# Last row group of a 2048 x 2048 matrix: rows split in place and turned by DMA in place of TensorE

## The edit

For the last group (S = 3) TensorE turns nothing. ScalarE scales the natural rows into float16 halves of 1024 columns (`last_high`, with the row sums as an accumulation), VectorE writes the low parts over the natural rows (`last_low`), and SyncE issues sixteen transposing DMAs of 128 x 1024 float16, in two runs of eight, into at_hi and at_lo. The high parts pass through four slots that lie in `sa`, the buffer of the block pairs, so the loads of the first two pairs wait for the transposes. The column sums of the last group are taken afterwards: blocks 0 to 4 by ScalarE (`act_columns`, one sum for each part), blocks 5 to 15 by VectorE (`last_columns`). Some moments, loads and a GpSimd instruction are put elsewhere in their engine's order.

```diff
 SyncE
+            def transpose_last(*ns):
+                for n in ns:
+                    j, h = n // 2, n % 2
+                    k, c = slice(h * H, (h + 1) * H), slice((NZD + j) * P, (NZD + j + 1) * P)
+                    sp.wait_ge(nh_done, n + 1)
+                    sp.dma_start_transpose(at_hi[:, k, c], sa_h[:, n % J, :]).then_inc(tr_hi[n], 16)
+                    sp.wait_ge(nl_done, n + 1)
+                    sp.dma_start_transpose(at_lo[:, k, c], nat_l[:, j, h, 0, :]).then_inc(tr_lo[n], 16)
...
-            load_pair(0)
-            load_pair(1)
             load_x(5)
             load_x(6)
             load_half(3, 0)
             load_x(7)
             load_half(3, 1)
             load_x(8)
-            for m in range(9, NZD + 1):
-                load_x(m)
+            transpose_last(0, 1, 2, 3)
+            load_x(9)
+            transpose_last(4, 5, 6, 7)
+            load_x(10)
+            load_x(11)
+            load_x(12)
+            load_pair(0)
+            load_pair(1)
 GpSimd
             for m in range(NB):
                 rstd(m, False)
+                z_low(m)
+                store(m)
                 if m == NZD - 1:
                     pool.wait_ge(dg_step, 12)
                     nc.gpsimd.tensor_tensor(dpow[:, :], degm[:, :], nhalf[:, :], ALU.pow).then_inc(dg_pow, 1)
-                z_low(m)
-                store(m)
 ScalarE
+            def last_high(*ns):
+                for n in ns:
+                    j, h = n // 2, n % 2
+                    act.wait_ge(sc_done, NS)
+                    act.wait_ge(ld_nat[j][h], 16 * NS)
+                    if n >= J:
+                        act.wait_ge(tr_hi[n - J], 16)
+                        act.wait_ge(nl_done, n - J + 1)
+                    nc.scalar.activation(sa_h[:, n % J, :], nat[:, j, h * (N // 2):(h + 1) * (N // 2)], ACT.Copy,
+                                         scale=s_a[:, NS - 1:NS], accum_out=rowsum[:, NZD + j, h:h + 1]).then_inc(nh_done, 1)
+            def act_columns(*ks):
...
+                        nc.scalar.activation(dump[:, 0:F], a[:, k, (NS - 1) * F:], ACT.Copy,
+                                             accum_out=s[:, k, NS - 1:NS]).then_inc(ls_done, 1)
...
-            for j in range(J):
-                sum_rows(3, j, 0)
-            sum_rows(3, 0, 1)
-            sum_rows(3, 1, 1)
             x1_out(6)
-            sum_rows(3, 2, 1)
-            sum_rows(3, 3, 1)
-            at_high(3, 0, 1, 2, 3, 4, 5, 6)
+            last_high(0, 1, 2, 3, 4, 5, 6, 7)
             x1_out(7)
-            at_high(3, 7, 8, 9, 10)
             x1_out(8)
-            at_high(3, 11, 12, 13, 14)
             x1_out(9)
-            at_high(3, 15)
+            act_columns(*range(OWN))          # OWN = 5
             x1_out(10)
 VectorE
+            def last_low(*ns):
...
+            def last_columns(*ks):
+                for k in ks:
+                    if k in (OWN, H):
+                        for n in range(k // H, 2 * J, 2):
+                            dve.wait_ge(tr_hi[n], 16)
+                            dve.wait_ge(tr_lo[n], 16)
+                    if k > OWN:
+                        dve.wait_ge(cs_done, k - OWN)
+                    nc.vector.tensor_tensor_reduce(bb[:, 1, 0, 0, :], at_hi[:, k, (NS - 1) * F:], at_lo[:, k, (NS - 1) * F:],
+                                                   1.0, 0.0, ALU.add, ALU.add, colsum[:, k, NS - 1:NS]).then_inc(cs_done, 1)
...
             moments(9)
-            at_low(3, 9, 10, 11)
-            dve.wait_ge(rs_done, 2 * NB)
+            dve.wait_ge(nh_done, 2 * J)
+            nc.vector.tensor_scalar(rowsum[:, NZD:NB, :], rowsum[:, NZD:NB, :], inv_a[:, NS - 1:NS], None,
+                                    ALU.mult).then_inc(rs_scaled, 1)
+            moments(10)
+            dve.wait_ge(rs_done, 2 * NZD)
+            dve.wait_ge(rs_scaled, 1)
             nc.vector.scalar_tensor_tensor(out=deg[:, :], in0=rowsum[:, :, 0], scalar=1.0, in1=rowsum[:, :, 1],
                                            op0=ALU.mult, op1=ALU.add).then_inc(dg_step, 1)
-            for S in range(NS - 1):
-                at_low(3, 12 + S)
+            last_columns(*range(OWN, H))
+            moments(11)
+            last_columns(*range(H, NB))
+            dve.wait_ge(ls_done, 2 * OWN)
+            dve.wait_ge(cs_done, NB - OWN)
+            nc.vector.tensor_tensor(colsum[:, :, :], colsum[:, :, :], lowsum[:, :, :], ALU.add).then_inc(cs_sum, 1)
+            dve.wait_ge(cs_sum, 1)
+            for S in range(NS):
                 degree_term(S)
-            at_low(3, 15)
-            degree_term(NS - 1)
-            moments(10)
 ...
-            moments(11)
             add(0)
             add(1)
 TensorE
-            group(2, places([12, 17, 25, 28, 30, 33, 35, 37, 40, 42, 44, 46, 48, 50, 52, 54]))
+            group(2, {divmod(23, NB): 0})     # the spread of the maximum alone
             group(3, {})                      # row block j waits for tr_hi, tr_lo of n = 2j and 2j + 1
```

More of the change, by code:

```diff
@@ L33, in build @@
     H = NB // 2
+    OWN = 5
     LOADS = [(0, 1), (1, 1), (2, 2), (4, 4), (8, 4), (12, 4)]
@@ L82, in build @@
         colsum = sb("colsum", [P, NB, NS], F32)
+        lowsum = sb("lowsum", [P, NB, NS], F32)
         deg = sb("deg", [P, NB], F32)
@@ L104, in build @@
             "p (k t f) -> p k t f", k=J, t=2)
+        sa_h = sa[:, :, :, :].rearrange("p n k f -> p (n k f)").bitcast(F16).rearrange("p (s c) -> p s c", s=J)
+        nat_l = nat[:, :, :].rearrange("p j n -> p (j n)").bitcast(F16).rearrange("p (j h t c) -> p j h t c", j=J, h=2, t=2)
         xr = at_hi[:, :, N // 2:N].bitcast(F32)
@@ L160, in build @@
         rs_done = sem("rs_done")
+        nh_done = sem("nh_done")
+        nl_done = sem("nl_done")
+        tr_hi = [sem(f"tr_hi{s}") for s in range(2 * J)]
+        tr_lo = [sem(f"tr_lo{s}") for s in range(2 * J)]
+        rs_scaled = sem("rs_scaled")
+        cs_done = sem("cs_done")
+        ls_done = sem("ls_done")
+        cs_sum = sem("cs_sum")
         x2_ready = sem("x2_ready")
@@ L235, in load_z @@
             def load_z(k):
-                sp.wait_ge(tb_ready, NS * NB)
-                sp.wait_ge(rs_done, NS * 2 * J)
+                for h in range(2):
+                    sp.wait_ge(tr_lo[k // J * 2 + h], 16)
                 sp.wait_ge(st_z[k % 2], 16 * (k // 2) + 16)
@@ L245, in load_pair @@
                 else:
-                    sp.wait_ge(s1_ready, NB)
+                    for s in range(2 * J):
+                        if s % J // 2 == n:
+                            sp.wait_ge(tr_hi[s], 16)
+                    sp.wait_ge(nl_done, 2 * J)
                 G, p = n // H, n % H
@@ L325, in _ @@
             nc.gpsimd.memset(colsum[:, :, :], 0.0).then_inc(consts, 1)
+            nc.gpsimd.memset(lowsum[:, :, :], 0.0).then_inc(consts, 1)
             nc.gpsimd.memset(rowsum[:, :, :], 0.0).then_inc(consts, 1)
@@ L331, in _ @@
             pool.wait_ge(w_step, 4)
-            pool.wait_ge(consts, 4)
+            pool.wait_ge(consts, 5)
             nc.gpsimd.tensor_tensor(wst[:, 6:7], wst[:, 5:6], nhalf[:, 0:1], ALU.pow).then_inc(w_tot, 1)
@@ L429, in at_high @@
                                          scale=s_a[:, S:S + 1], accum_out=colsum[:, k, S:S + 1]).then_inc(ah_done, 1)
+            def last_high(*ns):
[10 more added lines that the diff above has]
+                for k in ks:
+                    if k == 0:
+                        for n in range(0, 2 * J, 2):
+                            act.wait_ge(tr_hi[n], 16)
+                            act.wait_ge(tr_lo[n], 16)
+                    act.wait_ge(rs_done, 2 * NZD)
+                    for t, (a, s) in enumerate(((at_hi, colsum), (at_lo, lowsum))):
+                        if 2 * k + t > 0:
+                            act.wait_ge(ls_done, 2 * k + t)
+                        nc.scalar.activation(dump[:, 0:F], a[:, k, (NS - 1) * F:], ACT.Copy,
+                                             accum_out=s[:, k, NS - 1:NS]).then_inc(ls_done, 1)
             def normalise(m):
@@ L447, in x1_out @@
                 if m >= NZD:
-                    act.wait_ge(tb_ready, NS * NB)
+                    for s in range(2 * J):
+                        act.wait_ge(tr_lo[s], 16)
                 elif m >= 2:
@@ L483, in _ @@
                 act.dma_start(par[0:1, i:i + 1], a.rearrange("(a b) -> a b", a=1)).then_inc(ld_par, 16)
-            act.wait_ge(consts, 4)
+            act.wait_ge(consts, 5)
             nc.scalar.activation(wst[:, 4:5], nhalf[:, 0:1], ACT.Copy)
@@ L679, in at_low @@
                                                    op0=ALU.mult, op1=ALU.subtract).then_inc(at_done, 1)
+            def last_low(*ns):
+                for n in ns:
+                    j, h = n // 2, n % 2
+                    dve.wait_ge(nh_done, n + 1)
+                    nc.vector.scalar_tensor_tensor(out=nat_l[:, j, h, 0, :], in0=nat[:, j, h * (N // 2):(h + 1) * (N // 2)],
```

(30 more changed lines are left out.)

## The program it belongs to

```python
# block 1: a quantised graph layer
x = _layernorm(x + (adj / sf) @ quantised_relu(quantised(x) @ quantised(weight)) * scales)

# block 2: a normalised symmetric adjacency, applied to x and then adj to that
def adjacent_mat(adj):
    adj = adj + jnp.eye(adj.shape[0], dtype=adj.dtype)
    deg = jnp.sum(adj, axis=1)
    dinv = jnp.where(deg > 0, deg ** (-0.5), 0.0).astype(adj.dtype)
    return dinv[:, None] * adj * dinv[None, :]
b = adjacent_mat((A_c + A_c.T) * 0.5)      # A_c is the same adj
y = Coefficient2 @ b                       # Coefficient2 is adj
y = y @ x
x = _layernorm(x + y)
```

## The kernel as it stood

| | before |
|---|---|
| time, median of 3 | 530.55 us |
| the profiled execution | 530.59 us, span 528.5 us |
| granted TensorE clock | 0.998 of full |
| PE busy | 519.6 us (98%), 2618 matmuls |
| PE weight loads busy | 273.0 us (52%) |
| VectorE busy | 313.5 us (59%) |
| ScalarE busy | 195.1 us (37%) |
| GpSimd busy | 96.9 us (18%) |
| DMA | 63.34 MB, mean 120 GB/s |

### Profiler output for the unedited kernel

One profiled execution on the slowest core, in us unless ns is written; L12 is line 12 of the kernel. 1 busy time (PEld: TensorE's weight loads), 2 busy tenths in 40 slices (PEclk: granted clock), 3 DMA queues, 4 the chain that ended last, 5 costly groups with the idle time before them and its releaser, 6 DMA issues.

```text
span 528.5 us, 6722 instructions
## 1 busy us (share of the span) xinstructions
PE 519.6 (98%) x2618; PEld 273.0 (52%) x2618; DVE 313.5 (59%) x469; ACT 195.1 (37%) x361; POOL 96.9 (18%) x185
## 2 busy tenths in 40 slices
PE   8999999999999999999999999999999999999996
PEld 7688656455564444444444444444444444444444
DVE  5897788987798555889879979831031211111122
ACT  3688767888773233233233233311011010010000
POOL 2554000544256463000000000000011100010001
PEclk9999999999999999999999999999999999999999
DMA  8900545958436633323323233303022111112111
GB/s 291 404 22 1 182 176 164 307 189 292 184 120 232 211 134 120 103 100 117 116 84 120 87 113 98 102 0 120 0 81 79 41 64 57 40 41 79 41 40 40
DMA packets 27240, 63.34 MB, mean 120 GB/s; under 512 B 2633, under 2 KB 2889, under 8 KB 27081
## 3 DMA queue, kind: packets, MB, share of 16 engines
q1 hardware_dynamic: 24816, 55.45, 30.9%
q0 software_dynamic: 2240, 7.34, 3.6%
q10 hardware_dynamic: 152, 0.13, 0.1%
HBM read 50.33 MB, written 11.53 MB: 117 GB/s over the span
## 4 chain that ended last, share of the span: by engine, by line
PE 60%; DVE 0%; POOLq 0%; DVEq 0%; issue 0%; POOL 0%
PE ps L1084 31%; PE ps L1061 28%; DVE bb L729 0%; POOLq L49 0%; DVE x1t L891 0%; DVE lnb L881 0%; DVEq L49 0%; DVE bst L884 0%; DVE mv L886 0%; POOL rv L387 0%
## 5 line engine op out<-in xcount | busy, mean ns | idle before, releaser
L1061 PE MATMUL ps<-nat,bb 128*128 128x512 f16 x768 | 166.1, 379 | 0.1
L1061 PEld LDWEIGHTS ps<-nat,bb 128*128 128x128 f16 x768 | 75.0, 98 | 91.0 <-DVE bb L729 0.6
L697 DVE SCALAR_TENSOR_TENSOR lnb<-ps,c,lnb 128x512 f32<-128x512 f32 x31 | 23.2, 747 | 130.5 <-PE ps L1084 130.3
L991 PE MATMUL ps<-q_u,at_hi 128*128 128x512 f16 x256 | 97.0, 379 | 0.0
L991 PE MATMUL ps<-q_u,at_lo 128*128 128x512 f16 x256 | 97.0, 379 | 0.0
L440 ACT ACTIVATE x1t<-lnb,rv 128x512 f32<-128x512 f32 x31 | 25.2, 811 | 173.3 <-POOL rv L360 173.3
L472 ACT ACTIVATE bb<-sa,dk 128x512 f16<-128x512 f32 x64 | 43.9, 716 | 101.9 <-DVE sa L713 57.0
L1084 PE MATMUL ps<-nat,at_hi 128*128 128x512 f16 (+2 forms) x272 | 76.7, 366 | 0.0
L1084 PE MATMUL ps<-q_u,at_hi 128*128 128x512 f16 (+2 forms) x272 | 76.7, 366 | 0.0
L729 DVE SCALAR_TENSOR_TENSOR bb<-sa,dk,bb 128x512 f16<-128x512 f32 x64 | 47.1, 763 | 31.5 <-ACT bb L472 31.2
L353 POOL TENSOR_TENSOR rv<-mv,cst 128x1 f32<-128x1 f32 x15 | 2.9, 190 | 291.1 <-DVE mv L702 291.1
(11 more groups left out here) (105 smaller groups left out, 480.7 us busy)
## 6 DMA issues: line engine op xcount, KB each, us to landing
nat<-in_adj_dram SPq DMA_DIRECT2D x32, 512.0 KB, 7.6
sa<-in_adj_dram SPq DMA_DIRECT2D x32, 512.0 KB, 3.6
lnb<-in_x_dram SPq DMA_DIRECT2D x16, 256.0 KB, 3.2
x_scratch<-x1t POOLq DMA_DIRECT2D x16, 256.0 KB, 2.8
lnb<-x_scratch SPq DMA_DIRECT2D x16, 256.0 KB, 2.7
out_dram<-x1t SPq DMA_DIRECT2D x15, 256.0 KB, 2.0
at_hi<-in_x_dram SPq DMA_DIRECT2D x3, 1024.0 KB, 12.8
z_scratch<-bb POOLq DMA_DIRECT2D x12, 256.0 KB, 3.7
```

Source lines behind the costliest of these rows:

```text
L697: nc.vector.scalar_tensor_tensor(out=ts[:, i, :], in0=src, scalar=scale, in1=xe[:, i, :], op0=ALU.mult, op1=ALU.add).then_inc(freed, 1)
L991: mm = nc.tensor.matmul(ps[:, m % J, :], a[:, k, m * P:(m + 1) * P], q_sb[:, k, :], start=(k == 0 and a is at_hi), stop=(k == NB - 1 and a ...
L1061: mm = nc.tensor.matmul(ps[:, u_bank(i), :], bb[:, n % 2, a, kk, j * P:(j + 1) * P], z[:, k, t, :], start=(k == 0 and a + t == 0), stop=(k ...
```

## A guess before measuring

TensorE, 98% busy, was taken to bound the kernel, but the end to follow VectorE's first b part; transposes of 1.5 us put that part at about 190 us and the end at 541 us, range 529 to 566 us.

## On the chip

Change in run time: +3.0%.

The changed kernel takes 546.9 us (median of 4 runs, 544.41 to 548.23), the kernel before beside it 530.38 us (4 runs). The ratio is 1.0304, 95% interval 1.0262 to 1.0346: slower by 16.5 us. The profiled execution took 544.41 us, the fastest of the four.

The account below looks back on a forecast made before the run.

Parts of the forecast that it names:

- TensorE is freed and gains nothing from it: Group 2 on TensorE: sixteen turns of 0.44 us go, 7.0 us, but the slack is spent at the fourth pair.
- The end follows the first b part one for one: Third stage: the end moves with VectorE's first b part, not TensorE, as pairs hang on loads, moments and buffers.
- Later moments, then sums, degrees and adds in a row: VectorE before the third stage: last transpose near 168 us, moments 10 and 11 late, first b part about 190 us.
- The price of a transposing DMA: SyncE's queue: no row prices it; 1.5 us each gives 541 us, 2.5 us each some 560 us.
- the good case: SyncE's queue: transposes issue in 0.5 us and land in 3 us like plain DMAs; first b part 181 us, about 532 us.

## Review

### Why the prediction was right in its direction, and where it was wrong

The main cause: the end of this kernel follows the first b part that VectorE writes, not TensorE, and the change makes that part 15.1 us later (194.28 against 179.19 us in the profiles; the span is 14.1 us longer, the median 16.5 us). A b part is a scaled float16 part of the matrix that TensorE multiplies in the third stage. The last row group now comes through a stream of sixteen DMAs that holds SyncE's queue from 141 to 168 us. The loads of x, the column sums, the degrees and the adds come after it, one behind the other, and so do the normalised rows. The degrees are ready at 187.1 us in place of 164.2 us. Of the 16.5 us, 3.4 to 4.4 us came back when the loads of x were put between the transposes, and another 6.1 us, with the column sums gone as well, when small plain copies took the place of the transposes.

**TensorE is freed and gains nothing from it.** Foretold: sixteen turns of 0.44 us, 7.0 us, vanish from TensorE's queue, and the end does not move with them, since the slack of 11.6 us between the first b part and the third stage is spent by the fourth pair. Right. TensorE's last group ended at 187.1 us, 4.4 us earlier and not the 7.0 us that it could have been, with 2.5 us of waits for moments on the way; it then waited 14.7 us for b parts. In the kernel before with 48 of the 64 turns of the last group left out and nothing else changed, 5.2 us of TensorE's work were gone and the time fell by 1.7 us, from 529.7 to 528.0 us, as much as the first b part moved.

**The end follows the first b part one for one.** Right: in nine profiles whose first b part starts between 177.5 and 194.3 us the span ends 348.0 to 350.6 us later. It holds also where TensorE was ready first: with no column sums, the loads of x earlier and small plain copies in place of the transposes, it began the third stage at 187.0 us unhindered and gave everything back in a wait of 7.9 us at the third pair. That pair is written 18.6 us behind the first b part in this run and 19.9 us behind it in the kernel before. What is shown is that a later part costs its whole delay. An earlier one was seen only with fewer turns on TensorE. In the kernel before TensorE would reach the fourth pair at 207.1 us and its weight load starts at 207.3 us, after a wait of 0.57 us for the b part, so the two meet there; by these rows an earlier part alone could have gained some tenths of a us, which no run tried.

**Later moments, then sums, degrees and adds in a row.** Right in kind, too short in size. Foretold was a first b part at about 190 us for 1.5 us a transpose, with the last piece landed near 168 us and so some 22 us of work behind it; it was 195.0 us at the end of that part. The price of 1.5 us had no row behind it and came out near in part by luck: twelve transposes took 1.23 to 1.34 us, four took 1.6 to 3.3 us, 1.59 us in the mean, with the DMA engines 1.04 to 1.21 busy between 150 and 170 us, which the forecast did not have. The work behind it was sized well: from the landing of block 10 of x to the start of the first b part it took 22.1 us. The late start was not: the loads of x stood behind the last transpose, which left the queue at 168.3 us, and block 10 landed at 172.2 us, with VectorE idle for 12.1 us. Of the 5.9 us between the forecast 541 us and the median, 3.4 us are in the profiled execution (544.4 us), whose first b part is 5 us later than forecast and whose way from there to the end is some 1 us shorter than before; the other 2.5 us are the median over that execution, the fastest of four. With the loads of x 10 and 11 put between the transposes the idle time fell to 4.0 us and the kernel took 542.5 us.

**The price of a transposing DMA, and the good case.** This step failed. The forecast had the queue's issue as the only cost and said that DMAs like plain ones would give 532 us. Plain copies of the same pieces gave 543.5 us: they start at 0.6 to 0.7 us of issue and then stretch to 0.9 to 2.4 us, with the DMA engines 0.91 to 1.00 busy at 216 to 241 GB/s between 150 and 160 us, in pieces of 256 bytes. Transposes of a quarter of the data left these engines at 0.27 to 0.37 in that stretch and gave 543.0 us, with most of them still holding the queue for 1.24 us. So the stream had two limits, and only one was forecast. The Trainium skill, Advanced Engine Details and Errata, section X-Bar Transpose (TRN2), has transposing DMAs as fast as regular ones. For whole pieces the trace agrees only roughly (the sixteen held the queue for 27.2 us as transposes and 20.5 us as plain copies, with one load between them each time, and the kernel took 546.9 against 543.5 us); for pieces of two tiles it does not, with 1.24 us of issue against 0.60 to 0.63 us for plain copies of the same size.

**One chain was reckoned where there were several.** The forecast followed VectorE alone. The first b part also waits for row block 11: its store must have landed before ScalarE may write, and GpSimd's root of the degrees, which the change puts behind that store, before the scales are known. Block 11 is normalised at 181.6 us in place of 171.1 us. Some 6.5 us of this are there by block 9, since block 7 stands behind ScalarE's eight splits, two of which wait for slots that a transpose must empty (155.3 against 148.3 us); the rest is GpSimd's wait for the moments of block 10, whose x is late. With VectorE's eleven column sums of 0.73 us left out the kernel still took 543.6 us: the root came at 190.7 us after a wait of 5.2 us and the store at 191.6 us. With all column sums left out and the loads of x earlier it was 541.7 us, and there ScalarE waited 9.5 us for the stores of block 11. Each chain was within a few us of the next. So lifting one gave 3.3 to 4.4 us by the medians and 2.0 to 3.4 us by the ratios to the kernel before, clear of the changed kernel's interval, and barely, only for the earlier loads of x and for the quarter of the data.

**The stream's share.** With column sums out and x loads early, replacing the whole transposes by plain copies of a quarter of the data took the time from 541.7 to 535.6 us: 6.1 us are the stream's. What is left is 5.3 us over the kernel before. In that run's profile block 11 comes 6.4 us late and the first b part 6.4 us late, 8.1 us behind block 11 as in the kernel before, so the new place of the root adds nothing there. Block 7 is already 6.1 us late. ScalarE's splits were done 2.3 us before it, so they are not the cause in that run: its moments came 4.4 us late, behind four low parts on VectorE, and GpSimd's next three instructions took 3.7 us in place of 1.2. This is read from one profile; no run moved the moments or the low parts.

**The clock.** While TensorE waited, its granted clock fell to 0.50 (1.2 of 2.4 GHz, 191 to 199 us, and again 214 to 217 us after the second wait), and the 24 matmuls after the second wait took 6.65 us in place of 5.2. It did not move the end, by the constant distance above: the fourth pair waited for its b part all the same.

### What to carry to other kernels

An engine that is 98% busy may still not be the only one that sets the end (5.2 us less work for it gave 1.7 us here): look at how early the first input of the next stage is ready and where that lead is spent, and price a change by the move of that input. A transposition on TensorE brings its column sums almost for nothing in the copy out of PSUM (0.19 us of ScalarE for reading each); taken off it, the sums become a serial stage behind the last piece, and all that shares the queue of the new DMAs is late with them. Before single suspects are lifted, list the chains that end at the same wait: when they are of like length, each run alone says little, and only pairs of runs that differ in one thing, with the others already gone, give its share.

### What the runs showed of the hardware that was not expected

- A transposing DMA holds the issuing queue for 1.24 us with two tiles of 128 x 128 float16 (64 KB) and 1.34 us with eight (256 KB): between these two sizes it hardly depends on the size, as long as the DMA engines are free. A plain copy of the 64 KB held it for 0.60 to 0.63 us.
- Plain copies from SBUF to SBUF in pieces of 256 bytes, with the kernel's stores beside them, fill the DMA engines (share 1.00) at 241 GB/s; the loads and stores of the kernel before reach 370 GB/s at a share of 1.05 (165 to 170 us).
